# Graph network on one core: attention rounds with edges on the partitions

## The diff under test

In the attention rounds gathered rows stay as they come, with the edges on the partitions. The edge attributes are turned by TensorE and copied beside them by ScalarE. Queries come out with edges on the partitions, so a score is a product and a sum along the free axis. Scores of 16 tiles (4 chunks) are turned at once to 16 rows of 128; two short scans find the maximum of each node in its tile, a scan over one row of 16 tile ends carries the maximum from tile to tile, and one exponential gives the weights, turned back. A one-hot row of node offsets, compared in SBUF, times the weight is the moving side of a matmul that sums a tile by node; the sum is added to a resident accumulator of 97 rows by nodes at the tile's first node. The store of states and the gather at the round's end are gone, and the products after the round work straight from the accumulator. Tables of tile boundaries are built once, ahead of round 0, and stored to HBM.

```diff
+GC = 4           
+GT = GC * TC     
+UA = 12          
+NS = UA // GC
+B = 4
+LS = GC + 2
 # GpSimd
+                def gather_att(c, s, n):
+                    wait(pool, *sources_stored(q), (q.idx_ready, c + 1), (q.summed, c - UA + 1))
+                    for j in range(TC):
+                        pool.indirect_dma_start(xe_a[:, s, j * KA:j * KA + D], None, srcs[q.r], ...)
+                if q.kind == ATT:
+                    chunks(pool, q.steps, (0, gather_att), ring=UA)
+                    continue
 # ScalarE
+                    chunks(act, q.steps, (0, indices_att), (B + 2, kept), (B, edges_out), (B + 2, weights), ring=UA)
 # TensorE
                 def query(c, s, n):
-                    wait(pe, (q.in_ready[s], 16 * (TC + 2) * (n + 1)), (q.prod_ready, c - V + 1))
+                    v = s % U
+                    wait(pe, (q.edge_ready[v], ...), (q.edges_out, c - V + 1))
+                    for back, done in ((2, q.kept_out), (4, q.weight_out)):
+                        if (s - back) % GC == GC - 1 and not (isinstance(c, int) and c < back):
+                            wait(pe, (done, n * NS + (s - back) // GC + 1))
+                    for j in range(TC):
+                        last = nc.tensor.matmul(edge_ps(s)[:, j * DE:(j + 1) * DE], edge_in[:, v, j * P:(j + 1) * P], ident[0:DE, 0:DE],
+                                                is_transpose=True, start=True, stop=True)
+                    last.then_inc(q.edges_turned.sem, 1)
+                    wait(pe, (q.in_ready[v], ...), (q.prod_ready, c - V + 1))
                     for j in range(TC):
                         for i in range(3):
-                            last = nc.tensor.matmul(bank(QUERY, s)[0:KA, j * P:(j + 1) * P],
-                                                    win_att(s, j)[:, i * KA:(i + 1) * KA],
-                                                    sel[:, s, j * P:(j + 1) * P], start=i == 0, stop=i == 2)
+                            last = nc.tensor.matmul(ps[:, s % V, j * KA:(j + 1) * KA], sel[:, v, j * P:(j + 1) * P],
+                                                    win_att(v, j)[:, i * KA:(i + 1) * KA], start=i == 0, stop=i == 2)
                     last.then_inc(q.query_ready.sem, 1)
-                def score(c, s, n): ...
+                def turn_run(c, s, n):
+                    if not group(c, s, n):
+                        return
+                    g, gs_, tiles_n = group(c, s, n)
+                    wait(pe, (q.run_ready, 4 * g + 3), (q.ref_ready, g))
+                    nc.tensor.matmul(run_t[0:tiles_n, :], run_in[:, 0:tiles_n], ident[0:1, 0:1], is_transpose=True, ...)
+                    wait(pe, (q.kept_ready, g + 1), (q.edges_out, c + 1))
+                    nc.tensor.matmul(kept_ps(s, tiles_n), ones_row[:, :], kept_row[:, 0:tiles_n], ...)
+                def sums(c, s, n):
+                    wait(pe, (q.hot_ready, c + 1), (q.added, TC * (c - V + 1)))
+                    for j in range(TC):
+                        last = nc.tensor.matmul(ps[0:KA, V + s % V, j * P:(j + 1) * P], xe_a[:, s, j * KA:(j + 1) * KA],
+                                                weighted_hot[:, s % V, j * P:(j + 1) * P], start=True, stop=True)
+                    last.then_inc(q.summed.sem, 1)
-                    chunks(pe, q.steps, (0, turn), (0, query), (1, score), (3, back))
+                    chunks(pe, q.steps, (1, turn_scores), (2, turn_run), (0, query), (LS, sums), (1, turn_ends),
+                           (2, turn_weights), ring=UA)
 # VectorE
                 def product(c, s, n):
-                    nc.vector.tensor_tensor(prod[:, s % V, :], bank(QUERY, s)[0:KA, :], xe[0:KA, s, :], ALU.mult)\
+                    wait(dve, (q.query_ready, c + 1), (q.edges_out, c + 1), (q.rows_ready[s], 16 * TC * (n + 1)),
+                         (q.scored, c))
+                    nc.vector.tensor_tensor(prod[:, :], ps[:, s % V, 0:TC * KA], xe_a[:, s, :], ALU.mult)\
                         .then_inc(q.prod_ready.sem, 1)
+                    wait(dve, (q.prod_ready, c + 1))
+                    o = (s % GC) * TC
+                    nc.vector.reduce_sum(score[:, s // GC, o:o + TC], prod[:, :].rearrange("p (j f) -> p j f", f=KA),
+                                         axis=AX.X).then_inc(q.scored.sem, 1)
+                def segments(c, s, n): ...       # two scans of 16x128, once a group
+                def running(c, s, n): ...        # a scan and three operations on 1x16, once a group
+                def differences(c, s, n): ...    # two operations on 16x128, once a group
+                def hot(c, s, n):
+                    wait(dve, (q.weight_out, n * NS + s // GC + 1), (q.idx_ready, c + 1), (q.summed, c - V + 1))
+                    for j in range(TC):
+                        o = (s % GC) * TC + j
+                        last = nc.vector.tensor_scalar(weighted_hot[:, s % V, j * P:(j + 1) * P], iota_f[:, :],
+                                                       at_node[:, s, j:j + 1], weight[:, s // GC, o:o + 1],
+                                                       ALU.is_equal, ALU.mult)
+                    last.then_inc(q.hot_ready.sem, 1)
                 def accumulate(c, s, n):
-                    nc.vector.tensor_tensor(msg[:, s % V, :], diff[:, s % V, :], xe[0:KA, s, :], ALU.mult)\
-                        .then_inc(q.msg_ready.sem, 1)
-                    scan(c, s, decay[:, s % V, :], msg[:, s % V, :], ALU.mult, ALU.add)
-                def maxima(c, s, n): ...
+                    _, begins = nc.values_load_multi_w_load_instructions(
+                        first_i[0:1, cols(c, TC)], engines=[mybir.EngineType.DVE], ...)
+                    wait(dve, (q.summed, c + 1), (q.kept_out, n * NS + s // GC + 1))
+                    for j in range(TC):
+                        o = (s % GC) * TC + j
+                        of = acc[:, bass.ds(begins[j], P)]
+                        wait(dve, (q.added, TC * c + j))
+                        nc.vector.scalar_tensor_tensor(of, of, kept_part[:, s // GC, o:o + 1],
+                                                       ps[0:KA, V + s % V, j * P:(j + 1) * P], ALU.mult, ALU.add)\
+                            .then_inc(q.added.sem, 1)
-                    chunks(dve, q.steps, (0, product), (2, accumulate), (1, maxima))
+                    chunks(dve, q.steps, (1, segments), (2, differences), (0, product), (LS, hot), (LS + 1, accumulate),
+                           (1, running), ring=UA)
```

More of the change, by code:

```diff
@@ L44 @@
 V = 2
+GC = 4
+GT = GC * TC
+NG = -(-C // GC)
+UA = 12
+NS = UA // GC
+B = 4
+TB = -(-T // P)
+PF = 2 * P + 1
 BIG = 1e38
@@ L66, in gnn_kernel @@
     flags = dram("flags", (C, EC), u8)
-    states = [dram("states_sum", (EP, D), f32), dram("states_att", (EP, KA), f32)]
+    states = dram("states", (EP, D), f32)
+    pens = dram("pens", (T, PF), f32)
     ctx = ExitStack()
@@ L91, in gnn_kernel @@
         wquery = [sb(f"wquery{l}", [D + 1, KA]) for l in range(2)]
-        wvalue = [sb(f"wvalue{l}", [KA, D]) for l in range(2)]
+        wvalue = [sb(f"wvalue{l}", [KA, D + 1]) for l in range(2)]
         wself = [sb(f"wself{l}", [D + 1, D]) for l in range(2)]
@@ L145, in gnn_kernel @@
[L145 to L149, removed]
+        edges_a = sb("edges_a", [P, 3 * U * EC])
+        rows = edges_a[:, 0:U * EC].rearrange("p (u f) -> p u f", u=U)
+        hb = edges_a[:, U * EC:2 * U * EC].rearrange("p (u f) -> p u f", u=U)
+        xe = edges_a[:, 2 * U * EC:3 * U * EC].rearrange("p (u f) -> p u f", u=U)
@@ new lines, in gnn_kernel @@
+        xe_a = edges_a[:, 0:UA * TC * KA].rearrange("p (u f) -> p u f", u=UA)
+        sel = sb("sel", [P, U, 3 * EC], f8)
+        win_sb = sb("win_sb", [P, U * 2 * TC * 3 * D // 2])
+        win = win_sb[:, :].bitcast(bf16).rearrange("p (u f) -> p u f", u=U)
+        tile_dst, tile_prev, tile_f = [win_sb[:, i * TB * P:(i + 1) * TB * P].rearrange("p (b e) -> p b e", b=TB)
+                                       for i in range(3)]
+        tile_dst, tile_prev = tile_dst.bitcast(i32), tile_prev.bitcast(i32)
@@ new lines, in gnn_kernel @@
+        weight = sb("weight", [P, NS, GT])
+        row_pen = sb("row_pen", [1, 2, T])
+        row_pens = sb("row_pens", [1, NS, 2, GT])
+        run = sb("run", [1, 1 + NS * GT])
+        run_in = sb("run_in", [1, GT])
+        run_ref = sb("run_ref", [1, GT])
+        run_diff = sb("run_diff", [1, GT])
+        kept_row = sb("kept_row", [1, GT])
+        kept_part = sb("kept_part", [KA, NS, GT])
+        ones_row = sb("ones_row", [1, KA])
+        weighted_hot = pen
+        iota_w = sb("iota_w", [P, P], i32)
@@ L187, in gnn_kernel @@
         }
+        LS = GC + 2
+        gathered = {0: 1, 3: 2, 4: 3, 5: 4, 6: 5}
         class Signal:
@@ L276, in tables_stored, with chunks @@
             return sources_stored(q) + [(x, 16 * ((G - s + V - 1) // V)) for s, x in enumerate(q.dst_stored)]
-        def chunks(eng, C, *stages):
+        def chunks(eng, C, *stages, ring=U):
```

(103 more changed lines are left out.)

357 lines of the change are left out of this document (224 added, 133 removed).

## What the kernel has to compute

```python
q, k, v = x @ wq + bq, x @ wk + bk, x @ wv + bv      # [N, 64]
e = edge_attr @ we                                   # [E, 64] from [E, 32]
score = jnp.sum(q[dst] * (k[src] + e), -1) / jnp.sqrt(64)
a = jnp.exp(score - jax.ops.segment_max(score, dst, n)[dst])
alpha = a / jax.ops.segment_sum(a, dst, n)[dst]
out = jax.ops.segment_sum(alpha[:, None] * (v[src] + e), dst, n) + x @ ws + bs
```

## Where the time went without the edit

| | before |
|---|---|
| median of 3 runs | 8514.93 us (8513.28 to 8517.95) |
| profiled execution: its own time | 8517.88 us |
| span of the trace | 8516.0 us |
| TensorE matmul / weight load busy | 4546.4 / 2678.3 us |
| VectorE busy | 3805.3 us |
| ScalarE busy | 2041.9 us |
| GpSimd busy | 5686.8 us |

### One profiled run, no edit

The page is one execution under the profiler, slowest core; times in us unless marked ns, Lnnn a source line. Parts: engine busy times, 40 slices in busy tenths (PEclk is TensorE's granted clock), DMA queues, the critical chain, the costliest instruction groups (busy, mean ns, idle before and its releaser), DMA issues.

```text
span 8516.0 us, 126671 instructions
## 1 busy us (share of the span) xinstructions
PE 4546.4 (53%) x23315; PEld 2678.3 (31%) x23315; DVE 3805.3 (45%) x5438; ACT 2041.9 (24%) x4885; POOL 5686.8 (67%) x5874
## 2 busy tenths in 40 slices
PE   1333326666665666666633333666656666566664
PEld 0111113444443444444322222333323333233332
DVE  4444448999995999996133332111111111111112
ACT  0111113444442444443111111111111111111111
POOL 4777766666664666664277775777767777677776
PEclk9999997666665666665555555656556565555655
DMA  3555545555553555553233332444434444344443
GB/s 97 158 160 157 160 118 124 130 130 130 131 130 82 131 129 130 130 129 88 80 66 65 66 66 64 114 111 111 113 85 113 111 113 112 85 113 113 112 111 87
DMA packets 1950134, 948.64 MB, mean 111 GB/s; under 512 B 1302696, under 2 KB 1788018, under 8 KB 1950066
## 3 DMA queue, kind: packets, MB, share of 16 engines
q1 hardware_dynamic: 1442706, 674.48, 32.5%
q0 software_dynamic: 187392, 193.93, 10.8%
q10 hardware_dynamic: 319968, 79.47, 4.1%
HBM read 694.44 MB, written 252.51 MB: 111 GB/s over the span
## 4 chain that ended last, share of the span: by engine, by line
PE 22%; issue 19%; POOL 10%; DVE 1%; DMA 1%; ACT 1%; POOLq 0%; ACTq 0%; DVEq 0%
POOL rows L762 10%; PE ps L932 6%; PE ps L907 6%; PE ps L903 5%; PE ps L940 2%; PE ps L491 1%; PE ps L542 1%; PE ps L484 0%; DMA rows<-src_table,idx 0%; POOL agg L772 0%; DMA states_sum<-hb 0%; DMA agg<-states_sum,last_i 0%; DVE gx L564 0%; DVE agg L597 0%; DVE gs L565 0%
## 5 line engine op out<-in xcount | busy, mean ns | idle before, releaser
L762 POOL DMA_INDIRECT rows<-src_table,idx x5656 | 5484.5, 970 | 2538.7 <-issue 1624.4
L893 PE MATMUL ps<-ident,rows 128*64 128x128 f32 x3232 | 777.4, 390 | 1497.9 <-issue 744.5
L1022 DVE TENSOR_TENSOR_SCAN st<-pen,st,ps 128x512 f32<-128x512 f32 x300 | 384.0, 1280 | 2594.3 <-PE ps L932 2594.3
L903 PE MATMUL ps<-ident,rows 128*128 128x128 f32 x1212 | 563.5, 465 | 1162.5 <-issue 1020.0
L940 PEld LDWEIGHTS ps<-ident,st 64*128 64x128 f32 (+2 forms) x4444 | 749.4, 215 | 952.9 <-issue 922.9
L918 PE MATMUL ps<-sel,win 128*97 128x128 fp8e4 x4848 | 515.5, 282 | 849.4 <-issue 833.0
L893 PEld LDWEIGHTS ps<-ident,rows 128*64 128x64 f32 x3232 | 457.6, 156 | 1623.3 <-issue 1462.7
L940 PE MATMUL ps<-ident,st 64*128 64x64 f32 (+2 forms) x4444 | 889.1, 351 | 23.1 <-DVE st L1022 23.1
L1022 DVE TENSOR_TENSOR_SCAN st<-sel,st,ps 64x512 f32<-64x512 fp8e4 x402 | 511.2, 1272 | 838.2 <-issue 427.3
L918 PEld LDWEIGHTS ps<-sel,win 128*97 128x97 bf16 x4848 | 448.5, 174 | 987.8 <-issue 964.7
L926 PE MATMUL ps<-prod,eighth 97*97 97x512 f32 x808 | 726.0, 998 | 1.7 <-DVE prod L1057 1.7
(11 more groups left out here) (148 smaller groups left out, 4181.1 us busy)
## 6 DMA issues: line engine op xcount, KB each, us to landing
win<-dst_table SPq DMA_DIRECT2D x1616, 72.8 KB
win<-dst_table SPq DMA_DIRECT2D x2424, 48.0 KB
rows<-src_table,idx POOLq DMA_INDIRECT x5656
states_att<-hb SPq DMA_DIRECT2D x404, 194.0 KB
states_sum<-hb ACTq DMA_DIRECT2D x606, 128.0 KB
dst_b<-in_dst_row SPq DMA_DIRECT2D x202, 256.0 KB, 3.4
prev_b<-in_dst_prev SPq DMA_DIRECT2D x202, 256.0 KB, 4.1
states_sum<-hb SPq DMA_DIRECT2D x404, 128.0 KB
```

Of the source, the lines that this page charges most:

```text
L762: pool.indirect_dma_start(rows[:, s, j * D:(j + 1) * D], None, srcs[q.r], bass.IndirectOffsetOnAxis(ap=idx[:, s, j:j + 1], axis=0))\
L893: last = nc.tensor.matmul(bank(TURNED, s)[0:D, j * P:(j + 1) * P], rows[:, s, j * D:(j + 1) * D], ident[:, :], is_transpose=True, start=Tr ...
L903: nc.tensor.matmul(bank(TURNED, s)[:, at_j], rows[:, s, j * P:(j + 1) * P], ident[:, :], is_transpose=True, start=True, stop=False)
L1022: nc.vector.tensor_tensor_scan(st[0:w, s % V, :], d0, d1, init, op0, op1).then_inc(q.st_ready.sem, 1)
```

## Forecast, written ahead of the run

TensorE and VectorE waiting on each other were to bind at 6.1 us a chunk, maximum's path included: 8515 less 95 for chunks, less 70 at round ends, plus 25 for tables, gives 8375 us, range 7930 to 8780.

## Measured

Run time went up by 3.4%.

The kernel became slower: 8805.11 us (median of 8 runs, 8798.41 to 8812.33) against 8514.11 us beside it, a ratio of 1.0343 with a 95% interval of 1.0332 to 1.0354.

A forecast was written before the change was run, and what follows sets the result against it.

The forecast's parts named there:

- the ring: Attention chunk: TensorE and VectorE waiting on each other bind first; one turn takes 5.5 us, with hand-offs 5.7 us.
- the detour: Once a group, the running maximum crosses VectorE, ScalarE and TensorE before the next query: some 1.5 us, 0.4 a chunk.
- The rounds' ends: End of each attention round: stored states, gathered back by node, fall away, saving about 35 us a round.
- VectorE's load would no longer bind: Attention rounds: VectorE's work comes to about 4 us a chunk, so it no longer bounds.
- The gather as the next floor: Attention rounds: the gather would bound next at 5.0 us a chunk; with that alone two rounds lose 540 us.
- the tables: Ahead of round 0: the new tables cost about 25 us.
- The way to the other side: Attention chunks: hand-offs and running maximum cost 1 us more than reckoned, 7.1 us a chunk, 8780 us; slower 0.34.

## Review

### Why the prediction was wrong

The prediction was 8375 us, faster by 140; the kernel took 8805 us, slower by 291. The main cause of the measured outcome is the order in which TensorE and VectorE wait for each other in an attention chunk: VectorE makes an old chunk's one-hots only after the new chunk's product, TensorE sums with them before the next query, and every fourth chunk the running maximum crosses three engines before the query. A chunk takes 7.13 us in place of 6.33 (6.1 were predicted), 404 times. With the order alone changed (one-hots used a step later, the maximum's chain behind the query) the same work took 8453.85 us, 0.7% under the kernel before, though the granted clock of TensorE was no higher than 0.58.

Of the 430 us between forecast and result the chunks hold 417: some 0.4 us a chunk for the ring, 0.44 for the detour, 0.19 for the loop's edge, as said below. The rounds' ends add 48, and what comes ahead of the rounds takes off 34.

- **That VectorE's load would no longer bind: right.** Its busy time fell from 194 to 117 of 213 us, at 7.13 us a chunk 3.9 us, as reckoned (about 4). With all its updates at one fixed address, which takes the address arithmetic away, a plain chunk (at neither a group's nor the loop's end) stayed at 6.1 to 6.3 us. What the reckoning left out is idle time that VectorE's own sequencer makes: an update was put at 0.2 to 0.3 us; it takes 0.35 and, behind another update, stands behind 0.54 us in which the sequencer computes the address, 0.89 us in all, some 1.7 us a chunk. So with the ring cut (one-hots used a step later) a plain chunk still took 5.15 us or more.
- **The ring: right in kind, short in size.** The ring is one turn of the two engines that wait for each other: edge transposes and query on TensorE, product, sum and one-hots on VectorE, sums on TensorE. It was put at 5.7 us with hand-offs. The trace has 1.79 for edge transposes and query (said: 1.8), 1.14 for product and sum (1.0), 1.21 for one-hots (0.9), 1.92 for the sums (1.8): 6.06 us, at most positions 6.1 to 6.3 from product to product. The one-hots, estimated from an operation of twice the columns, missed by most.
- **The detour: the step that failed worst.** The detour is the way of the running maximum, once a group of four chunks, over VectorE, TensorE and ScalarE ahead of the next query. It was put at 1.5 us a group, 0.4 a chunk. It takes 3.35 us on the mean, 0.84 a chunk. The chain of small operations was counted, at 1.5 us where the trace of one such chunk has 2.35, but not that it stands behind VectorE's four updates in program order, 1.6 us more, so that TensorE waits 3.9 us there between two chunks. With the chain moved behind the query the kernel took 8598.23 us, ratio 1.0089.
- **The loop's edge: not in the sum at all.** VectorE works in a loop of 12 chunks. At its end it pauses 2.8 us or more after the branch, worth 2.3 us, 0.19 a chunk, some 77 us in two rounds. What makes the pause was not tested.
- **The gather as the next floor, 5.0 us a chunk: right.** With the order changed and a fixed address the rounds ran at 5.01 us a chunk and the kernel took 7935.56 us.
- **The rounds' ends and the tables: overstated.** Leaving out the store and the gather of states was to save 35 us a round; it saved 20 between the rounds and 2 after the second. The tables were to cost 25 us; the first gather of source rows came 8.6 us later, yet the first attention product 9 us earlier, for a reason that stays open.
- **The way to the other side.** Named was a ring and detour that cost 1 us a chunk more than reckoned: 7.1 us and 8780 us. The chunk came out at that, but 0.19 of the miss is the loop's edge, which was not part of that case. It was given a chance of 0.34, with the range ending at its own time.
- **The clock** was not priced. The granted clock fell from 0.66 to 0.53 in these rounds. The two TensorE terms of the ring missed by only 0.1 us together, so the clock is little of the miss. With TensorE given matmuls of zeros to fill its waits the mean clock was 0.67 and the kernel took 8764.75 us, by the ratios (1.0343 and 1.0282) some 50 us less; most of the sums still ran at the low level (1.99 us instead of 1.09), so a clock that stays high could be worth more than that.

### What to carry to other kernels

When work moves from one loaded engine to several, write down the turn of the loop: for each engine the program order within one step, and which wait closes the circle. A stage used in the same step in which it is made puts two engines in series; one more step of lag cost nothing here but a buffer already there, and took most plain chunks from 6.2 us to between 5.15 and 5.6. A short chain across engines also costs what stands ahead of each of its links in program order: here 1.6 us on top of a chain of 2.35. And a mean granted clock does not tell at which level the work on the critical path ran.

### What the runs showed of the hardware

- VectorE's loop of 12 chunks has 598 recorded instructions, and after its branch the sequencer is silent for 2.8 to 3.4 us each time; TensorE's loop of 405 pays 0.13 to 0.18 us, ScalarE's of 142 and SyncE's of 283 some 0.26 us. Before, VectorE's loop had 88 and paid 0.19 us. The instruction queue moved 264 packets instead of 43. With the updates at a fixed address VectorE's loop had 394, the queue moved 213 packets, and the branch still paid 3.2 to 3.6 us. The Trainium skill, "Runtime: NRT & Kernel Launch", section "Instruction fetch mechanics", says that a taken branch whose target is no longer held forces a fetch before the engine goes on; the silence on VectorE and the packets agree with that. No run shows from which length of a loop the pause comes.
- An address from a register costs VectorE 0.54 us ahead of each update that waits for the one before: register operations of 0.19, 0.05 and 0.04 us with gaps between. With a constant address and the same wait the gap was 0.1 us. The Trainium skill, "Perfetto Trace Analysis", section "Sequencer Loop", has control instructions executed by the sequencer itself while engine instructions go to a queue; that VectorE idles while its sequencer computes an address behind a wait agrees.
- The four fp32 sums of a chunk (128 columns each, eight records in the trace) took 1.09 us at a granted clock of 1.00 (2.4 GHz) and 1.99 us at 0.50 (1.2 GHz). Filling TensorE's waits with matmuls of zeros raised the mean granted clock from 0.53 to 0.67, but the chunks whose sums ran wholly at the high level only from 1 to 131 of 404, and the time fell by 0.6%.
